# Normalizing and turning two of four batches ahead of the first score, and the other eight tiles one by one within the first batch's attention

## The chip, the cores and the metric

One core of a Trainium2 chip runs the whole program in one launch. The metric is the device time of that launch in microseconds (us), the median of several runs. The profile comes from one further execution. The engines are PE (TensorE, matrix products and transposes), DVE (VectorE), ACT (ScalarE), POOL (GpSimd) and SP (which issues the DMAs); each takes its own instructions in the order written, and they wait for each other on semaphores.

## The reference

x has 4 batches of 512 tokens with 512 channels. Three residual layers follow each other:

```python
x = x + attn(layernorm(x), weight_qkv, weight_proj)   # causal, 16 query heads in 4 groups, D = 128
x = x + xattn(layernorm(x), ctx, ctx)                 # 32 query heads of 16, 8 key heads
x = x + ffn(layernorm(x), ...)                        # 8 experts, the best 2 of each token, and a shared part
```

Only the first matters here. For each of the 4 groups, weight_qkv gives 4 query heads, one key and one value head; the scores are scaled, masked causally and put through softmax; the products with the values go through weight_proj. The layernorm is (x - mean) / sqrt(var + 1e-5) per token.

## The kernel before

Every float32 product of the first layer is made of three products of two parts, a high part (a rounded copy, made by ACT, names ending in h) and a low part (the rest, a subtraction on DVE, names ending in l): high x high, high x low, low x high.

**Layout.** res holds x as 16 tiles of 128 tokens, 4 per batch. For the products the normalized tiles must lie with channels on the partitions, so each is turned (transposed) by PE: DVE normalizes a tile into `staged`, one of four slots (`turnable`, L1674), PE turns its four blocks of 128 x 128 into a PSUM bank (`turn_tile`, L1099, through `turned`, L194), ACT copies the high part to xh (`high`, L1466), DVE writes the low part to xl (`low`, L1657). Before a tile can be normalized, its batch needs moments (L199, four BATCH_NORM_STATS2 and small steps on DVE), a power on POOL (L929) and one Newton step on DVE, the roots (L221, four small instructions).

**The start.** DVE normalizes batch 0, splits the six pieces of the first group's weights, and then goes through batches 1, 2 and 3 one by one: roots, the next batch's moments, four normalizations, four lows (`lows`, L1697; loop at L1723). PE runs the five chains (12 matmuls each) of `PROLOGUE` (L115), that is keys, values and three query heads of batch 0, with the turns of tiles 4 to 7 behind the third chain and of tiles 8 to 15 behind the fifth. Then comes the wait `pe.wait_ge(s_xl, TILES)` (L1142), for the low parts of all 16 tiles, then the turned values, then the first score.

**The attention.** Groups run one after the other, in each the 4 batches, in each 16 units: 4 heads by 4 query tiles. Unit i of a head has a score (L1123) of 128 (i + 1) columns, a maximum on DVE (L1733), an exponential on ACT (L1493), a weighing on DVE (L1741 and L1742), a turn of the probabilities on PE (L1226), their high part on ACT (L1533) and low part on DVE (L1774). After four units of a head one PV follows (L1236) with its high and low part (L1538, L1782). The next projections run in between as side work: the chains q3, k, v, q0, q1 and q2 of the next batch, and the output products y0 to y3 of the batch before. The first batch of the first group has no output products.

The order is written out by hand: `attention_steps` (L88) makes one list of operations, step by step (step s scores unit s + 1 and turns unit s - 1; the dictionary of `side_work` says at which s a chain stands), and PE, ACT and DVE all walk that same list (`group`, L1203, L1518, L1796). DVE runs a turn's low part one operation late, behind the next maximum and weighing. Chains share two PSUM banks in turn: `chain_taken` (L1148) makes a chain wait until the chain two before it has been read.

**The queues.** SP issues the loads of x and of the first group's weights at once, then wo_raw (the group's part of weight_proj, 1 MB, L714), then waits for uses in the attention before it loads the next group's weights. wo_raw is split by ACT and DVE in four pieces, `split_out` (L1527, L1711), at steps 9, 11, 13 and 15 of a group's first batch; y0 needs them at step 3 of the second.

Of the kernel before, what the change touches and what calls it, by code (L numbers as in the profile page):

```python
# [6 lines left out]
P = 128  # L7
# [22 lines left out]

SPLIT_OUT = [9, 11, 13, 15]

# [55 lines left out]
def attention_steps(first, last):  # L88

    ops = []
    for b in range(BATCH):
        plan = side_work(b, first, last)
        for s in range(UNITS + (5 if b == BATCH - 1 and last else 0)):
            score, done = b * UNITS + s + 1, b * UNITS + s - 1
            if s < UNITS and score < BATCH * UNITS + (not last):
                ops.append(("score", score))
            if b == 0 and s in SPLIT_OUT:
                ops.append(("split_out", SPLIT_OUT.index(s)))  # L100
            if b == BATCH - 1 and 2 <= s < 2 + NPROJ and not last:
                ops.append(("split_in", s - 2))
            ops += [("chain", c, b if (c, s) == ("q3", 1) else (b + 1) % BATCH) for c in plan.get(s, []) if c[0] != "y"]
            ops += [("out", int(c[1]), b if s > UNITS else b - 1) for c in plan.get(s, []) if c[0] == "y"]
            ops += START_CHAINS.get((b, s), []) if last else []
            if s <= UNITS + 1 and done % TOK_TILES == 0 and (done >= TOK_TILES or not first):
                ops.append(("pv", done // TOK_TILES - 1))
            if s <= UNITS and (done >= 0 or not first):
                ops.append(("turn", done))
            ops += START_END.get((b, s), []) if last else []  # L110
    return ops

PROLOGUE = [(0, ()), (1, ()), (2, range(4, 8)), (3, ()), (4, range(8, 16))]  # L115
N_PRE = len(PROLOGUE)


def is_chain(op):
    return op[0] == "out" or (op[0] == "chain" and op[1] != "vt")  # L120

# [11 lines left out]


def walk(place):


    c, t, k = (TOK_TILES, 1, 0) if place == FIRST else (0, 0, 0)
    for op in STEPS[place]:
        yield op, c, t, k  # L140
        c += is_chain(op)
        t += is_turn(op)
        k += is_chain(op) and op[0] == "chain"


def chains_done(g, c):

    return N_PRE - TOK_TILES + N_CHAIN * g + c + 1

# [274 lines left out]
def build(nc, x, ctx_in, w_qkv_t, w_proj_t, gate_t, w1_t, w2_t, w3_t, kinds, out):  # L424
# [11 lines left out]
    with ExitStack() as whole:  # L436
# [149 lines left out]

        with ExitStack() as come:
            staged = come.enter_context(nc.sbuf_tensor("staged", [P, QPG, SEQ], F32))
        al = sba("al", [P, QPG, SEQ], F32R)
# [118 lines left out]
        def _(sp):  # L708
            for b in range(BATCH):
                sp.dma_start(res[:, b * TOK_TILES:(b + 1) * TOK_TILES, :], x_v[b]).then_inc(s_x[b], 16)  # L710
                if b == 0:
                    for n in range(NPROJ):
                        sp.dma_start(w_raw[:, :, columns(n)], w_v[0][:, :, columns(n)]).then_inc(s_wp[n], 16)
            sp.dma_start(wo_raw[:, :, :], wo_v[0]).then_inc(s_wo, 16)  # L714
            for g in range(GROUPS - 1):
# [380 lines left out]
        def _(pe):  # L1096
            pe.wait_ge(s_cst, 6)

            def turn_tile(t):  # L1099
# [3 lines left out]
                for c in range(KC):  # L1103
                    last = turned(pe, ps[:, S_BANK + t % 4, c * P:(c + 1) * P],
                                  staged[:, t % 4, c * P:(c + 1) * P], ident[:, :])
                last.then_inc(s_xt, 1)
# [26 lines left out]
            for n, behind in PROLOGUE:  # L1133
# [6 lines left out]
                for t in behind:  # L1140
                    turn_tile(t)
            pe.wait_ge(s_xl, TILES)  # L1142
            pe.wait_ge(s_q, 2)
# [4 lines left out]
            def chain_taken(g, place, c):  # L1148
# [4 lines left out]
                elif before[0][0][0] == "out":  # L1153
                    i, b = before[0][0][1:]
                    pe.wait_ge(s_res, TILES * g + b * TOK_TILES + i + 2)
                elif before[0][0][1] == "v":
                    pe.wait_ge(s_q, N_QKV * g + N_PRE + before[0][1] + 1)
# [45 lines left out]
            def group(g, place):  # L1203
                for op, c, t, k in walk(place):
# [39 lines left out]
                    elif op[0] == "out":  # L1244
# [7 lines left out]
                        if place == LAST and b == BATCH - 2 and c % 2:  # L1252
# [210 lines left out]
        def _(act):  # L1463
            act.nop().then_inc(s_exp, 1)
            act.nop().then_inc(s_te, 1)
            def high(t):  # L1466
                act.wait_ge(s_xt, t + 1)
                act.copy(xh[:, :, t * P:(t + 1) * P],
                         ps[:, S_BANK + t % 4, :].rearrange("p (c n) -> p c n", c=KC)).then_inc(s_xh, 1)

            for t in range(TOK_TILES):
                high(t)

# [24 lines left out]
            for n, behind in PROLOGUE:  # L1498
                act.wait_ge(s_g, n + 1)
                take(n, 0, n % 2).then_inc(s_q, 1)  # L1500
                for t in behind:
                    high(t)
            act.wait_ge(s_t, 1)
# [14 lines left out]
            def group(g, place):  # L1518
                for op, c, t, k in walk(place):
# [133 lines left out]
        def _(dve):  # L1653
            dve.nop().then_inc(s_res, 1)
            dve.nop().then_inc(s_tl, 1)
            count = Count(s_dve)
            def low(t):  # L1657
                dve.wait_ge(s_xh, t + 1)
                cols = slice(t * P, (t + 1) * P)
                dve.tensor_tensor(xl[:, :, cols], ps[:, S_BANK + t % 4, :].rearrange("p (c n) -> p c n", c=KC),  # L1660
                                  xh[:, :, cols].bitcast(F32), ALU.subtract).then_inc(s_xl, 1)
# [34 lines left out]

            def lows(b):  # L1697

                for t in range(b * TOK_TILES, (b + 1) * TOK_TILES):
                    turnable(t)  # L1700

                if b in (1, 2):
                    low_chain(2 * b, 0, 0, 2 * b + 1)
                for t in range(b * TOK_TILES, (b + 1) * TOK_TILES):
                    low(t)
                if b == 1:
                    low_chain(3, 0, 1, 4)

# [19 lines left out]
            low_values(0, 1, 2)  # L1728
# [67 lines left out]
            def group(g, place, base):  # L1796
# [6 lines left out]
                for op, c, t, k in walk(place):  # L1803
# [58 lines left out]
            used = group(0, FIRST, base)  # L1862
            assert used == N_UNIT
            for g in range(1, GROUPS - 1):
# [280 lines left out]
```

## Time and profile before

| | us |
|---|---|
| median of 3 runs (lowest, highest) | 1789.67 (1785.88, 1790.28) |
| the profiled execution, its own time | 1792.72 |
| its span, first to last instruction | 1790.8 |
| PE busy, share of the span | 1696.3, 95% |
| DVE busy | 1215.4, 68% |
| ACT busy | 925.9, 52% |
| mean granted TensorE clock | 0.964 |

A busy time is the sum of the spans of an engine's instructions. PE's instructions are pipelined and overlap, so a busy PE is not PE at its peak. The granted clock is a share of full speed; it has two levels, 1.2 and 2.4 GHz, and a value between them is a mean over a stretch in which both occurred. An idle time in square brackets behind a row is that of the engine ahead of the instruction, with what ended it. Instructions of DVE and ACT in a row start a little before the one ahead has ended, so the time that one of them occupies its engine is read from start to start.

### The profile page before, as it was taken

Reading aid. Unit: us, or ns where it says so; the run is one execution under the profiler, and the core shown is the slowest. Engines: PE = TensorE matmul, PEld = TensorE weight load, DVE = VectorE, ACT = ScalarE, POOL = GpSimd, SP = SyncE. Lnnn points to the kernel's source line nnn. Section 1 sums busy time; section 2 is a strip of 40 time slices with the busy share of each in tenths; the row PEclk is TensorE's granted clock in tenths of the full one; section 3 lists DMA queues with packets and bytes.
Section 4 is the critical chain, followed back from the end, with each engine's and each line's share of the span. In section 5 each row is a group of like instructions: output and inputs, shape, how many; then the busy total and the mean of one; then the engine's idle time right before and its main releaser. Section 6 shows DMA issues by size and latency. Waiting matters only on the chain.

```text
span 1790.8 us, 26292 instructions
## 1 busy us (share of the span) xinstructions
PE 1696.3 (95%) x9497; PEld 1298.3 (72%) x9497; DVE 1215.4 (68%) x2733; ACT 925.9 (52%) x1937; POOL 182.7 (10%) x297
## 2 busy tenths in 40 slices
PE   5799999999999999988899999998899999999998
PEld 4688888888888888875533333333599999999997
DVE  6666666666666666666589899997334256676766
ACT  2444445445444444442378787876532146666641
POOL 1000000000000000020122213221104200000024
PEclk9899999999999999997699999999789999999999
DMA  4000100010000000014033444441203277877847
GB/s 153 1 1 7 30 1 25 1 36 1 25 0 19 18 24 1 1 35 94 29 94 87 131 139 136 139 137 41 99 1 118 83 256 265 293 274 279 286 143 233
DMA packets 103203, 167.20 MB, mean 93 GB/s; under 512 B 8324, under 2 KB 52356, under 8 KB 102308
## 3 DMA queue, kind: packets, MB, share of 16 engines
q1 hardware_dynamic: 97956, 148.74, 25.9%
q0 software_dynamic: 5120, 16.78, 2.8%
q8 instruction: 77, 1.26, 0.3%
q14 instruction: 50, 0.41, 0.1%
HBM read 116.15 MB, written 49.28 MB: 92 GB/s over the span
## 4 chain that ended last, share of the span: by engine, by line
PE 78%; DVE 17%; ACT 3%; issue 2%; POOL 1%; DMA 0%; POOLq 0%; ACTq 0%
PE ps L190 44%; DVE xmax L1767 9%; PE ps L196 9%; PE ps L1433 8%; PE ps L1236 7%; PE ps L1318 4%; PE ps L1188 3%; PE ps L1308 2%; DVE al L1782 1%; DVE stats L207 1%; ACT ah L1538 1%; PE ps L1369 1%; DVE ptl L1774 1%; DVE probs L1733 1%; DVE xo L1904 1%
## 5 line engine op out<-in xcount | busy, mean ns | idle before, releaser
L1767 DVE TENSOR_REDUCE xmax<-ps 128x1 f32<-128x512 f32 x512 | 320.8, 682 | 36.5 <-PE ps L1188 35.7
L1560 ACT ACTIVATE xp<-ps 128x512 f32<-128x512 f32 x512 | 273.2, 602 | 99.2 <-PE ps L1308 98.2
L1493 ACT ACTIVATE probs<-probs,nmax 128x128 f32<-128x128 f32 (+3 forms) x256 | 144.1, 563 | 160.7 <-DVE nmax L1733 160.7
L1188 PE MATMUL ps<-k,q 48*128 48x512 f32 x512 | 207.9, 485 | 7.3 <-DVE xmax L1767 4.2
L1308 PE MATMUL ps<-q,k 50*128 50x512 f32 x512 | 198.8, 474 | 5.9 <-ACT xp L1560 5.9
L1188 PEld LDWEIGHTS ps<-k,q 48*128 48x128 f32 x512 | 87.1, 194 | 144.4 <-DVE xmax L1767 114.9
L1533 ACT CAST pth<-ps 128x128 fp32r<-128x128 f32 (+3 forms) x256 | 107.0, 418 | 86.0 <-PE ps L196 86.0
L1318 PE MATMUL ps<-xp,vx 128*32 128x512 f32 x1024 | 142.3, 630 | 0.8 <-issue 0.8
L1733 DVE CUSTOM_DVE_ANT_0 probs<-ps,mask 128x128 f32<-128x128 f32 (+3 forms) x256 | 123.5, 483 | 10.0 <-PE ps L190 9.8
L1774 DVE TENSOR_TENSOR ptl<-ps,pth 128x128 fp32r<-128x128 f32 (+3 forms) x256 | 123.8, 484 | 2.0 <-ACT pth L1533 2.0
L196 PE MATMUL ps<-ident,probs 128*128 128x128 f32 x640 | 113.1, 275 | 8.7 <-DVE ptl L1774 6.6
L190 PE MATMUL ps<-w12h,x_h 128*128 128x352 f32 x568 | 121.0, 335 | 0.0
L1782 DVE TENSOR_TENSOR al<-ps,ah 128x512 fp32r<-128x512 f32 x64 | 44.3, 691 | 107.1 <-ACT ah L1538 107.1
L190 PE MATMUL ps<-w12h,x_l 128*128 128x352 f32 x568 | 116.0, 326 | 0.0
L190 PE MATMUL ps<-w12l,x_h 128*128 128x352 f32 x568 | 115.6, 326 | 0.0
L190 PE MATMUL ps<-xh,wh 128*128 128x512 f32 x384 | 111.6, 414 | 2.1 <-DVE wl L1711 2.1
L1947 DVE TENSOR_TENSOR w12l<-w_raw,w12h 128x1408 fp32r<-128x1408 f32 x56 | 90.7, 1620 | 27.8 <-ACT w12h L1591 27.8
L1742 DVE TENSOR_SCALAR probs<-probs,rinv 128x128 f32<-128x128 f32 (+3 forms) x256 | 99.5, 389 | 9.1
L1538 ACT CAST ah<-ps 128x512 fp32r<-128x512 f32 x64 | 37.6, 587 | 131.5 <-PE ps L1236 131.5
L196 PEld LDWEIGHTS ps<-ident,probs 128*128 128x128 f32 x640 | 81.7, 141 | 32.5 <-DVE probs L1742 10.3
L190 PE MATMUL ps<-xh,wl 128*128 128x512 f32 x384 | 105.1, 396 | 0.0
L1308 PEld LDWEIGHTS ps<-q,k 50*128 50x128 f32 x512 | 81.4, 194 | 31.9 <-ACT xp L1560 26.5
(188 smaller groups left out, 3553.1 us busy)
## 6 DMA issues: line engine op xcount, KB each, us to landing
w_raw<-in_w_t SPq DMA_DIRECT2D x56, 704.0 KB, 5.9
w_raw<-in_w_t SPq DMA_DIRECT2D x28, 768.0 KB, 5.8
q<-q_way SPq DMA_DIRECT2D x64, 192.0 KB, 3.2
rows_x<-w_raw SPq DMA_DIRECT2D x39, 256.0 KB, 3.4
mixed<-rows_x SPq DMA_DIRECT2D x39, 256.0 KB, 4.3
rows_y<-y_s SPq DMA_DIRECT2D x39, 256.0 KB, 5.4
q_way<-q_hi SPq DMA_DIRECT2D x32, 256.0 KB, 4.3
w_raw<-in_w_qkv_t SPq DMA_DIRECT2D x24, 256.0 KB, 2.9
```

What stands on the lines that cost most here:

```text
L190: last = pe.matmul(dst, lhs, rhs, start=(n == 0), stop=(n == len(pairs) - 1))
L196: return pe.matmul(dst, src, ident, start=True, stop=True, is_transpose=True)
L1188: pe.matmul(ps[:, bank, :], q3[rows, m % 4, h // 2, i * P:(i + 1) * P].bitcast(F32R), k3[rows, m % KV, :].bitcast(F32R), start=True, stop= ...
L1236: pv = pe.matmul(ps[:, O_BANK + h % 2, j * P:], v[:, b % 2, j, :], p[:, 4 * j:3 * j + TOK_TILES, :].rearrange("p i n -> p (i n)"), start=( ...
L1308: pe.matmul(ps[:, XST + n % 3, :], k3[rows, m % KV, t * P:(t + 1) * P].bitcast(F32R), q3[rows, m % 4, h // 2, :].bitcast(F32R), start=True ...
L1318: ins = pe.matmul(ps[VW * h:VW * (h + 1), XO, :], vx[:, n // KV % 2, n % KV, j, :], xp[:, n % 2, h, j, :], start=(j == 0), stop=(j == TOK_ ...
L1433: ins = pe.matmul(ps[:, HY + n % 2, :], lhs, rhs, start=(step.opens and m == 0), stop=(step.closes and m == len(pairs) - 1))
L1493: act.activation(probs[u % 4][:, 0:w], probs[u % 4][:, 0:w], ACT.Exp, scale=-1.0, bias=nmax[:, u % 4:u % 4 + 1], accum_out=rsum[:, u % 4:u ...
L1560: act.activation(xp[:, m % 2, h, t, :], ps[:, XST + n % 3, :], ACT.Exp, scale=X_SCALE).then_inc(s_xe, 1)
L1733: dve.tensor_tensor_reduce(probs[u % 4][:, 0:w], ps[:, S_BANK + u % 2, 0:w], mask[:, SEQ - w:], -1.0, LARGEST, ALU.add, ALU.min, nmax[:, u ...
L1767: dve.tensor_reduce(xmax[:, m % 2, h % 2, h // 2, i:i + 1], ps[:, bank, :], AX_X, ALU.max, negate=True).then_inc(s_xmax, 1)
L1774: dve.tensor_tensor(ptl[:, i:4 * i + 1:3, :], ps[:, T_BANK + (1 + t) % 2, 0:(i + 1) * P].rearrange("p (j n) -> p j n", n=P), pth[:, i:4 * ...
```

## The change

Only batches 0 and 1 are normalized and turned ahead of the first score (`EARLY_TILES`, 8). DVE's order there is written out anew: moments of batch 1 come ahead of k's low part, and the moments of batches 2 and 3 between the low parts of q0, q1 and q2. The tiles 8 to 15 follow within the first batch of the first group by three new kinds of operation in the list: `norm` (the roots of a batch), `stage` (normalize a tile) and `xt` (turn it, high part, low part), at the steps of `LATE_TILES`. An `xt` is a chain: it uses the two banks of the chains in its turn. `staged` is gone; the normalized tiles lie in wo_raw, whose first load therefore waits until all 16 high parts are made (s_xh), and the four splits of wo move to steps 13, 14 and 15 of the first batch and 0 of the second, in the first group alone.

```diff
-SPLIT_OUT = [9, 11, 13, 15]
+SPLIT_OUT = {(0, 9): 0, (0, 11): 1, (0, 13): 2, (0, 15): 3}
+FIRST_SPLIT_OUT = {(0, 13): 0, (0, 14): 1, (0, 15): 2, (1, 0): 3}
+EARLY_TILES = 2 * TOK_TILES
+LATE_TILES = {0: [("norm", 2), ("stage", 8), ("stage", 9)], 1: [("stage", 10)], 2: [("xt", 8), ("stage", 11)],
+              3: [("xt", 9), ("norm", 3), ("stage", 12)], 4: [("xt", 10), ("stage", 13)], 5: [("xt", 11), ("stage", 14)],
+              6: [("xt", 12), ("stage", 15)], 8: [("xt", 13), ("xt", 14)], 10: [("xt", 15)]}
...
             ops += [("out", int(c[1]), b if s > UNITS else b - 1) for c in plan.get(s, []) if c[0] == "y"]
+            ops += LATE_TILES.get(s, []) if first and b == 0 else []
...
-PROLOGUE = [(0, ()), (1, ()), (2, range(4, 8)), (3, ()), (4, range(8, 16))]
+PROLOGUE = [(0, ()), (1, ()), (2, range(4, EARLY_TILES)), (3, ()), (4, ())]
...
+            sp.wait_ge(s_xh, TILES)
             sp.dma_start(wo_raw[:, :, :], wo_v[0]).then_inc(s_wo, 16)
...
-            pe.wait_ge(s_xl, TILES)
+            pe.wait_ge(s_xl, EARLY_TILES)
             pe.wait_ge(s_q, 2)
             turn_v(1)
...
+                    elif op[0] == "xt":
+                        pe.wait_ge(s_xn, op[1] + 1)
+                        chain_taken(g, place, c)
+                        for j in range(KC):
+                            ins = turned(pe, ps[:, G_BANK + c % 2, j * P:(j + 1) * P],
+                                         wo_raw[:, op[1] % 4, j * P:(j + 1) * P], ident[:, :])
+                        ins.then_inc(s_g, 1)
                     elif is_chain(op):
                         n = piece_of(op[1])
+                        if place == FIRST and op[1] == "k" and op[2] >= EARLY_TILES // TOK_TILES:
+                            pe.wait_ge(s_xl, TOK_TILES * (op[2] + 1))
...
+                    elif op[0] == "xt":
+                        act.wait_ge(s_g, chains_done(g, c))
+                        high(op[1], G_BANK + c % 2)
...
             def turnable(t):
                 if t >= 4:
-                    dve.wait_ge(s_xt, t - 3)
-                normal(staged[:, t % 4, :], t).then_inc(s_xn, 1)
+                    dve.wait_ge(s_xt if t < EARLY_TILES else s_xh, t - 3)
+                normal(wo_raw[:, t % 4, :], t).then_inc(s_xn, 1)
...
             moments_of(0)
             roots_of(0)
+            turnables(0)
             lows(0)
             for n in range(NPROJ):
                 split_in(n, n + 1)
+            moments_of(1)
             low_chain(0, 0, 0, 1)
-            moments_of(1)
-            for b in range(1, BATCH):
-                roots_of(b)
-                if b < BATCH - 1:
-                    moments_of(b + 1)
-                lows(b)
+            roots_of(1)
+            turnables(1)
+            low_chain(2, 0, 0, 3)
+            lows(1)
+            moments_of(2)
+            low_chain(3, 0, 1, 4)
+            moments_of(3)
+            low_chain(4, 0, 0, 5)
             low_values(0, 1, 2)
...
+                    elif op[0] == "norm":
+                        roots(dve, count, norm, op[1] * TOK_TILES, TOK_TILES, s_pow, op[1] + 1)
+                    elif op[0] == "stage":
+                        turnable(op[1])
+                    elif op[0] == "xt":
+                        low(op[1], G_BANK + c % 2)
```

## Rows read from the trace of the kernel before

**Rows 1.** Stages: PE, PEld, DVE, ACT, POOL busy (instructions), PEclk, DMA share, GB/s.
```profile
57.00:101.00 44.00, 39.15 (x206) 32.89 (x205) 28.93 (x94) 23.25 (x64) 0.00 (x0) 0.92 0.00 1
101.00:150.00 49.00, 48.52 (x266) 41.35 (x266) 30.77 (x95) 22.07 (x60) 0.00 (x0) 1.00 0.00 1
...
63.50:70.50 7.00, 3.47 (x23) 2.69 (x21) 5.88 (x21) 4.41 (x13) 0.00 (x0) 1.00 0.00 1
70.50:75.40 4.90, 4.88 (x21) 4.09 (x22) 1.25 (x2) 0.75 (x2) 0.00 (x0) 0.65 0.00 0
75.40:85.90 10.50, 10.50 (x60) 9.00 (x60) 6.50 (x23) 6.08 (x16) 0.00 (x0) 1.00 0.01 2
```

**Rows 2.** Chain of waits at the start: start us, us, what.
```profile
29.67 2.47 DVE stats L207 x4
...
58.45 0.28 DVE probs L1733
```

**Rows 3.** Timeline ahead of the first score: start, us, engine, line [idle before <-releaser].
```profile
17.12 3.69 DVE L1711 TENSOR_TENSOR wl<-w_raw,wh 128x512 fp32r<-128x512 f32 x6
...
19.79 1.91 PE L190 MATMUL ps<-xh,wl 128*128 128x512 f32 x4
...
24.05 0.69 DVE L1685 TENSOR_TENSOR kl<-ps,kh 128x512 fp32r<-128x512 f32 x1 [3.25 <-ACT kh L1483]
...
24.66 2.46 DVE L207 BATCH_NORM_STATS2 stats<-res 128x6 f32<-128x512 f32 x4
...
28.87 0.16 DVE L226 TENSOR_TENSOR nt<-rstd 128x4 f32<-128x4 f32 x1 [1.12 <-POOL rstd L933]
...
29.30 0.60 ACT L1487 ACTIVATE qh<-ps 128x512 fp32r<-128x512 f32 x1 [2.13 <-PE ps L190]
...
32.67 1.91 DVE L1672 TENSOR_SCALAR staged<-res,mv,rstd 128x512 f32<-128x512 f32 x4
...
35.09 2.47 DVE L1660 TENSOR_TENSOR xl<-ps,xh 128x512 fp32r<-128x512 f32 x4
...
56.52 0.67 PE L196 MATMUL ps<-ident,v_t 128*128 128x128 f32 x4 [1.40 <-DVE xl L1660]
```

**Rows 4.** Timeline of the first batch's attention, DVE and PE.
```profile
64.31 0.69 DVE L1688 SCALAR_TENSOR_TENSOR ql<-ps,qh 128x512 fp32r<-128x512 f32 x1 [3.11 <-ACT qh L1487]
...
70.52 0.33 PE L1236 MATMUL ps<-pth,vh 128*128 128x128 f32 x1 [1.72 <-DVE ptl L1774]
...
74.85 0.69 DVE L1733 CUSTOM_DVE_ANT_0 probs<-ps,mask 128x512 f32<-128x512 f32 x1 [0.18 <-PE ps L190]
...
76.19 0.28 DVE L1733 CUSTOM_DVE_ANT_0 probs<-ps,mask 128x128 f32<-128x128 f32 x1
...
79.07 0.69 DVE L1685 TENSOR_TENSOR kl<-ps,kh 128x512 fp32r<-128x512 f32 x1 [1.62 <-ACT kh L1483]
...
79.67 0.41 DVE L1733 CUSTOM_DVE_ANT_0 probs<-ps,mask 128x256 f32<-128x256 f32 x1
...
79.90 1.09 PE L190 MATMUL ps<-xh,wh 128*128 128x512 f32 x4
...
81.81 0.68 DVE L1774 TENSOR_TENSOR ptl<-ps,pth 128x512 fp32r<-128x512 f32 x1
...
103.70 0.68 DVE L1774 TENSOR_TENSOR ptl<-ps,pth 128x512 fp32r<-128x512 f32 x1
104.58 0.22 PE L1236 MATMUL ps<-pth,vh 128*128 128x128 f32 x1
```

**Rows 5.** Timeline, ACT: a tile's high part and two exponentials.
```profile
13.33 0.59 ACT L1468 CAST xh<-ps 128x512 fp32r<-128x512 f32 x1 [11.12 <-PE ps L196]
...
65.64 0.72 ACT L1493 ACTIVATE probs<-probs,nmax 128x512 f32<-128x512 f32 x1 [1.21 <-DVE nmax L1733]
...
66.61 0.40 ACT L1493 ACTIVATE probs<-probs,nmax 128x128 f32<-128x128 f32 x1
```

**Rows 6.** The loads of wo_raw, all four.
```profile
DMA to landing us min/median/max: 5.0/5.3/12.5
```

More of the change, by code:

```diff
@@ L98, in attention_steps @@
                 ops.append(("score", score))
-            if b == 0 and s in SPLIT_OUT:
-                ops.append(("split_out", SPLIT_OUT.index(s)))
+            if (b, s) in (FIRST_SPLIT_OUT if first else SPLIT_OUT):
+                ops.append(("split_out", (FIRST_SPLIT_OUT if first else SPLIT_OUT)[b, s]))
             if b == BATCH - 1 and 2 <= s < 2 + NPROJ and not last:
@@ L111, in attention_steps @@
     return ops
-PROLOGUE = [(0, ()), (1, ()), (2, range(4, 8)), (3, ()), (4, range(8, 16))]
+PROLOGUE = [(0, ()), (1, ()), (2, range(4, EARLY_TILES)), (3, ()), (4, ())]
 N_PRE = len(PROLOGUE)
 def is_chain(op):
-    return op[0] == "out" or (op[0] == "chain" and op[1] != "vt")
+    return op[0] in ("out", "xt") or (op[0] == "chain" and op[1] != "vt")
 def is_turn(op):
@@ L132 @@
 assert N_CHAIN % 2 == 0 and N_TURN % 2 == 0 and N_HEAD % 2 == 0
+N_LATE = TILES - EARLY_TILES
 def walk(place):
-    c, t, k = (TOK_TILES, 1, 0) if place == FIRST else (0, 0, 0)
+    c, t, k = (TOK_TILES - N_LATE, 1, 0) if place == FIRST else (0, 0, 0)
     for op in STEPS[place]:
@@ L146, in chains_done @@
 def chains_done(g, c):
-    return N_PRE - TOK_TILES + N_CHAIN * g + c + 1
+    return N_PRE - TOK_TILES + N_LATE + N_CHAIN * g + c + 1
 def turns_done(g, t):
@@ L585, in build @@
         ah = sba("ah", [P, QPG, SEQ], F32R)
-        with ExitStack() as come:
-            staged = come.enter_context(nc.sbuf_tensor("staged", [P, QPG, SEQ], F32))
         al = sba("al", [P, QPG, SEQ], F32R)
@@ L1104, in turn_tile @@
                     last = turned(pe, ps[:, S_BANK + t % 4, c * P:(c + 1) * P],
-                                  staged[:, t % 4, c * P:(c + 1) * P], ident[:, :])
+                                  wo_raw[:, t % 4, c * P:(c + 1) * P], ident[:, :])
                 last.then_inc(s_xt, 1)
@@ L1155, in chain_taken @@
                     pe.wait_ge(s_res, TILES * g + b * TOK_TILES + i + 2)
+                elif before[0][0][0] == "xt":
+                    pe.wait_ge(s_xl, before[0][0][1] + 1)
                 elif before[0][0][1] == "v":
@@ L1465, in _, with high, early_high @@
             act.nop().then_inc(s_te, 1)
-            def high(t):
+            def high(t, bank):
+                act.copy(xh[:, :, t * P:(t + 1) * P],
+                         ps[:, bank, :].rearrange("p (c n) -> p c n", c=KC)).then_inc(s_xh, 1)
+            def early_high(t):
                 act.wait_ge(s_xt, t + 1)
-                act.copy(xh[:, :, t * P:(t + 1) * P],
-                         ps[:, S_BANK + t % 4, :].rearrange("p (c n) -> p c n", c=KC)).then_inc(s_xh, 1)
+                high(t, S_BANK + t % 4)
             for t in range(TOK_TILES):
-                high(t)
+                early_high(t)
             def split_in(n, value):
@@ L1501, in _ @@
                 for t in behind:
-                    high(t)
+                    early_high(t)
             act.wait_ge(s_t, 1)
@@ L1656, in _, with low @@
             count = Count(s_dve)
-            def low(t):
+            def low(t, bank):
                 dve.wait_ge(s_xh, t + 1)
                 cols = slice(t * P, (t + 1) * P)
-                dve.tensor_tensor(xl[:, :, cols], ps[:, S_BANK + t % 4, :].rearrange("p (c n) -> p c n", c=KC),
+                dve.tensor_tensor(xl[:, :, cols], ps[:, bank, :].rearrange("p (c n) -> p c n", c=KC),
                                   xh[:, :, cols].bitcast(F32), ALU.subtract).then_inc(s_xl, 1)
@@ L1695, in low_values, with turnables @@
                                   vh[:, b % 2, :, :].bitcast(F32), ALU.subtract).then_inc(s_tl, 1)
+            def turnables(b):
+                for t in range(b * TOK_TILES, (b + 1) * TOK_TILES):
+                    turnable(t)
             def lows(b):
                 for t in range(b * TOK_TILES, (b + 1) * TOK_TILES):
[L1700 to L1707, printed above, removed]
+                    low(t, S_BANK + t % 4)
             def split(dst, hi, raw, value):
@@ L1862, in _ @@
             used = group(0, FIRST, base)
-            assert used == N_UNIT
+            base += used - N_UNIT
             for g in range(1, GROUPS - 1):
```

## The prediction

> **What bounds the kernel now.** The change touches only the start, so I read that by stages first, then the chain of waits and the order of time inside it. From 101 us on PE is busy for 48.5 of 49 us: what is late at 101 us stays late, and what is early stays early [rows 1]. Ahead of that lie two stretches where PE is not the bound. In the first, up to the first maximum at 58.45 us, the chain of waits alternates between DVE's moments (three of 2.4 to 2.5 us, one stands), short PE chains and the turning of tiles [rows 2]: normalization runs one batch after the other, and all four batches stand ahead of the first score. The second is the first batch's attention, 57 to 101 us, where PE is busy for 39.15 and DVE for 28.93 of 44 us [rows 1]. DVE's free 15 us lie in a few long waits, the first of them 3.11 us for q3's chain, later ones for the PVs and for k [rows 4]. So the change moves work from a stretch that DVE and ACT pace into one where DVE has room, but at places that the written order sets.
>
> **Part 1: the start.** All on DVE's queue, with PE and ACT looked up where DVE waits.
> - The six splits end at 20.8 (17.12 + 3.69). DVE then stood idle for 3.25 us until kl at 24.05; now the moments of batch 1 go there. They took 3.09 (from 24.66 to 27.75, which is 28.87 less the 1.12 that DVE waited for POOL), so they end at 23.9. POOL's power takes that 1.12 again and the four steps of the roots 0.80 (28.87 to 29.67), so the four normalized tiles (1.91) are ready at 27.8 rather than 34.6 [rows 2, 3].
> - PE's first three chains do not change, nor does ACT's first qh at 29.30. With its 0.60 and the 0.69 of the low part DVE is at 30.6. PE turns tiles 4 to 7 right behind the third chain, as they are ready, and ACT's copies come at once.
> - From there DVE is continuous: four lows 2.48 (four took 2.47), moments of batch 2 3.09, low of q1 0.62, moments of batch 3 3.09, low of q2 0.62, low of v 0.62. 30.6 + 10.5 = 41.1, so the first maximum comes at about 41.2 instead of 58.45: **17.2 us earlier** [rows 2, 3]. PE is ready before that: 16 turns at 0.11, two chains of at most 3.3 (three times 1.09) and v's turns (0.67) from 29.3 on give its first score at 38 to 39 [rows 3, 4]. So the two moments still ahead of the first score cost 6.2 us on the path; they are what is late next.
> - Gone from here: two times four normalizations, turns, highs and lows. None is deleted; all are paid below. POOL's four powers keep their order, and each comes with its moments.
>
> **Part 2: the first batch.** Times are counted from the first maximum. DVE gets 8 normalizations (0.48 each in a row), 8 lows (0.62) and two roots (0.80): 10.4 us. ACT gets 8 highs (0.59): 4.7. PE gets 32 turns, four in 0.45 to 0.67 [rows 3 to 5]. The engines take their work in the order written, so the sum is made step by step.
> - Steps 0 and 1: roots of batch 2 and tiles 8 and 9 take 1.8 us and lie in DVE's 3.11 us wait for q3's chain; they cost nothing as long as q3's low part can start at 5.86, as it did (64.31) [rows 4]. Tile 10's normalization comes behind it and costs 0.48: step 2 starts at 6.96.
> - A step without a late tile occupies DVE for 1.34 (maximum 512 wide, 74.85 to 76.19); 256 and 384 wide follow each other in 2.75 (79.67 to the end of the low turn, 82.42), of which I give the first 1.2 and the second 1.54; for 128 wide I take 1.2 as its neighbour [rows 4]. A late tile adds its low and the next tile's normalization, 1.10, and a wait: ACT's high stands behind the exponential of the same step's maximum. For the 512 wide step ACT needs 0.72 + 0.59 and two hand-overs of some 0.06 after the maximum, DVE's own work there lasts 0.65 (75.54, the maximum's end, to 76.19), so DVE waits about 0.75; the others' exponentials are shorter (0.40 at 128 wide) and DVE's own work longer, so 0.3 to 0.4 [rows 4, 5]. That makes steps 2 to 4 3.2, 3.4 (with the second roots) and 2.7, and the low turn that releases the first PV comes 1.54 into step 5: 6.96 + 9.3 + 1.54 = 17.8, against 12.0 before (70.52 less 58.45, less the hand-over). **5.8 us lost.** PE's turns of tiles 8 to 11 are hidden there, since PE is the one that waits: busy for 3.47 of 7 us [rows 1].
> - Then PE goes on as it did from 70.52, with tile 12's turn (0.45 to 0.8) added, so k's low part, which began at 79.07, ends 6.7 late, at 28.0. In step 8 tiles 13 and 14 come together, and the v chain takes the accumulator bank that tile 13 leaves, so it waits for tile 13's low: a maximum of 0.34, 1.3 until ACT has its high, 0.62 for the low. v's chain starts at 30.2 against 21.45 (79.90), **8.75 lost** [rows 4]. Behind that wait on PE's queue stand the second PV and everything later.
> - Tile 15's turn adds 0.45 on PE: 9.2.
> - wo_raw now holds the staged tiles, so its load is issued only after the last high, at 38.4. Two of the four landings took 5.3 or less, the longest 12.5 [rows 6]. 38.4 + 5.3 = 43.7; ACT reaches the first split of wo at about 43.3 and has nothing urgent until q1's chain ends at about 44.1: nothing lost. Behind ACT's wait stand exponentials; without that cover it costs what the landing is late. On SP's queue only the next group's weights stand behind the wait, and they are not due before batch 3.
> - The splits of wo move to four steps in a row, 0.62 more for DVE in step 14 and in the first of batch 1. The low turn ahead of the fourth PV ended at 104.38, 0.2 ahead of that PV [rows 4], so there is little slack: I count 0.8.
> - Sum: 9.2 + 0.8 = **10.0 us lost**, against 17.2 won.
>
> The bounds of what the trace does not show. A late tile handed through three engines within a step has no row. Behind the first PV it costs nothing at best (DVE's free time takes it; nothing is taken away there, so no gain); at worst every tile costs 1.10 + 0.75, 14.8 for eight, and with 1.6 for the roots and 0.8 for the splits 17.2. I take the walk, which lies between. The q3 chain after PE's new pause can run at either clock: 0.8 won or 1.5 lost. wo_raw: 0 to 6.8.
>
> **A clock term.** In 70.50 to 75.40 the granted clock was 0.65, right behind the stretch where PE was half idle, then 1.00 [rows 1]. I keep that loss as it was. The Trainium skill ("TensorE: Matmul & The Clock Gate", section "What's actually happening") says that the throttled state is the default and activity lifts it; as PE will be idle ahead of the first PV for longer than before, by that rule the whole PV is slow, not its last part: an estimate of 0.9 us more, so 1783.4. The trace agrees as to the fall.
>
> **Sum.** 17.2 - 10.0 = 7.2 us faster. The profiled execution took 1792.72 us (span 1790.8), 3.05 above the median of 1789.67. So 1785.5 for such an execution, 1782.5 at the median. Under 0.3%, 5.4 us, is what I call no change.
>
> **Rivals.**
> - *The gaps take more* (16%). DVE's free time covers all behind the first PV, so only the 5.8 us stay lost: 11.4 faster, 1778.3. For it: PE, not DVE, paced 75 to 101 us (10.5 of 10.5 us busy up to 85.9 [rows 1]). Against: the v chain's wait for tile 13's bank is in the order.
> - *Each tile is paid in full* (21%). The upper bound, 17.2 lost for 17.2 won: 1789.7. For it: three engines pass a tile on in sequence, and there are two accumulator banks. A late wo_raw ends in the same place (6.8 of the 7.2 gone). Against: steps 0 and 1 have a real gap.
> - *TensorE stays slow through the first batch* (6%). If PE's gaps between late tiles keep the clock at 1.2 GHz, the chains k, v, q0, q1 and q2 take 2.4 us more each (three times 1.91 as at 19.79 instead of 1.09 as at 79.90 [rows 3, 4]): 12 us, so 4.8 slower, 1794.5. It turns the sign from the third such chain on. The 0.65 speaks for it; against it that the clock stood at 1.00 as soon as PE was continuously busy, from 75.4 on [rows 1]. The Trainium skill, same page, section "HAM oscillation", says that repeated waits bring the slow clock back again and again; one fall agrees, a repetition within the batch no row here shows.
> - That the late tiles hold up what reads them is excluded by the order: batch 2's k chain comes a whole batch later.
>
> **Chances.** The forecast has 57%, with a range of its own of 1779.5 to 1786. Three quarters of it lie beyond 5.4 us; with the first rival that is 0.60 for faster. The rest of the forecast and most of the second rival give 0.33 for no change; the third, with a little of the second, 0.07 for slower. The range for 8 in 10 reaches over the first two rivals: 1777 to 1790.
>
> **What would show it.** The first maximum at about 41 us, with two moments ahead of it that lie among the lows; the first PV about 18 us behind the first maximum; DVE's lows of the late tiles waiting for ACT's highs, 0.3 to 0.8 each; v's chain waiting for a low part, some 30 behind the first maximum; ACT not standing at the first split of wo. From batch 1 on all is shifted by one amount. The prediction is wrong if the first maximum comes after 44, if ACT waits for wo_raw by over 2 us, or if the clock is below 0.8 behind the k chain.

## The result and the profile after

The changed kernel takes 1779.46 us (median of 16 runs), the kernel before 1789.43 (16 runs): a ratio of 0.9953, 95% interval 0.9940 to 0.9967, or 8.4 us less (6 to 10.7); the two medians alone are 10.0 apart. Forecast were 7.2 us less and a median of 1782.5. The two profiled executions are 13.7 us apart, 1777.1 against 1790.8 us of span; why that is more than the change does is settled below.

The stages of the changed kernel, columns as in [rows 1] (its lines of code stand 11 to 28 lines further down, since the code grew):

```profile
39.00:97.00 58.00, 49.14 (x248) 40.76 (x249) 41.42 (x128) 29.11 (x77) 0.01 (x1) 0.89 0.05 19
101.00:150.00 49.00, 48.52 (x263) 41.21 (x262) 30.69 (x96) 22.16 (x60) 0.00 (x0) 1.00 0.00 1
50.50:57.60 7.10, 2.97 (x12) 2.44 (x11) 6.47 (x21) 3.93 (x11) 0.00 (x0) 0.76 0.00 1
57.60:62.30 4.70, 4.65 (x19) 4.04 (x20) 1.78 (x4) 0.90 (x3) 0.00 (x0) 0.64 0.00 0
62.30:75.00 12.70, 11.71 (x69) 9.89 (x68) 8.26 (x26) 6.67 (x17) 0.00 (x0) 1.00 0.00 1
```

From its first maximum to the start of its fourth PV the first batch's attention now takes 57.8 us instead of 46.1 (58.45 to 104.58 in [rows 2] and [rows 4]), and it begins 19.4 us earlier. From 101 us on PE is as busy as it was. In the 7 us ahead of the first PV DVE is busy for 6.47 of 7.1 us and PE for 2.97: DVE paces that stretch. The clock is at 0.76 in these 7 us, where [rows 1] has 1.00; over the first PV it is at 0.64 (0.65 in [rows 1]), and behind it full, as it was.

The start in the changed kernel's timeline, answering [rows 3]:

```profile
20.55 2.47 DVE L219 BATCH_NORM_STATS2 stats<-res 128x6 f32<-128x512 f32 x4
...
27.63 0.60 ACT L1512 ACTIVATE qh<-ps 128x512 fp32r<-128x512 f32 x1 [2.14 <-PE ps L202]
...
28.86 2.48 DVE L1688 TENSOR_TENSOR xl<-ps,xh 128x512 fp32r<-128x512 f32 x4
...
31.26 2.46 DVE L219 BATCH_NORM_STATS2 stats<-res 128x6 f32<-128x512 f32 x4
...
34.84 2.46 DVE L219 BATCH_NORM_STATS2 stats<-res 128x6 f32<-128x512 f32 x4
...
39.03 0.28 DVE L1761 CUSTOM_DVE_ANT_0 probs<-ps,mask 128x128 f32<-128x128 f32 x1
```

The moments of batch 1 lie where DVE stood idle; those of batches 2 and 3 lie one behind the other among the lows and are the last long pieces ahead of the first maximum (39.03; 41.2 was forecast). The first batch of the changed kernel, answering [rows 4] (the first row is a stage, with the clock over q3's chain):

```profile
40.00:43.00 3.00, 3.00 (x9) 2.49 (x8) 2.79 (x12) 0.75 (x3) 0.00 (x0) 0.50 0.00 0
...
46.00 0.69 DVE L1716 SCALAR_TENSOR_TENSOR ql<-ps,qh 128x512 fp32r<-128x512 f32 x1 [2.98 <-ACT qh L1512]
...
49.11 0.69 DVE L1688 TENSOR_TENSOR xl<-ps,xh 128x512 fp32r<-128x512 f32 x1 [0.62 <-ACT xh L1489]
...
54.91 0.69 DVE L1688 TENSOR_TENSOR xl<-ps,xh 128x512 fp32r<-128x512 f32 x1 [0.28 <-ACT xh L1489]
...
57.65 0.33 PE L1249 MATMUL ps<-pth,vh 128*128 128x128 f32 x1 [3.21 <-DVE ptl L1802]
...
64.32 0.69 DVE L1688 TENSOR_TENSOR xl<-ps,xh 128x512 fp32r<-128x512 f32 x1 [0.62 <-ACT xh L1489]
...
67.55 0.63 PE L208 MATMUL ps<-ident,wo_raw 128*128 128x128 f32 x4 [0.51 <-DVE kl L1713]
...
69.62 1.19 PE L202 MATMUL ps<-xh,wh 128*128 128x512 f32 x4 [0.48 <-DVE xl L1688]
...
83.29 0.62 ACT L1552 CAST woh<-wo_raw 128x512 fp32r<-128x512 f32 x1 [0.39 <-DMA wo_raw<-in_w_proj_t]
...
91.17 0.52 PE L208 MATMUL ps<-ident,probs 128*128 128x128 f32 x3 [0.45 <-DVE ptl L1802]
...
92.61 0.63 PE L208 MATMUL ps<-ident,probs 128*128 128x128 f32 x4 [0.56 <-DVE vl L1722]
...
96.86 0.33 PE L1249 MATMUL ps<-pth,vh 128*128 128x128 f32 x1 [0.34 <-DVE ptl L1802]
```

The lows of the late tiles wait for ACT's highs (0.62, 0.28, 0.62), the v chain waits for a low part (69.62, that is 30.6 behind the first maximum; 30.2 was forecast), and the load of wo_raw costs 0.39 on ACT, which stands idle then. The three PE waits from 91 us on come from the splits of wo, now in four steps in a row; the run pieces, below, shows it. q3's low part stands 7.0 us behind the first maximum, where 5.9 was counted on: q3's chain ran at a granted clock of 0.50.

### The profile page after: what moved, and what is told of

It is laid out like the page before. It is cut to its first block, busy times and chain, and to the rows that moved or that the text cites. A ratio compares the mean times of both kernels' runs of the same rounds, so it can differ in the third digit from the quotient of the medians.

```text
span 1777.1 us, 26294 instructions
## 1 busy us (share of the span) xinstructions
PE 1686.8 (95%) x9497; PEld 1292.6 (73%) x9497; DVE 1214.5 (68%) x2733; ACT 924.8 (52%) x1937; POOL 181.8 (10%) x297
## 4 chain that ended last, share of the span: by engine, by line
PE 77%; DVE 17%; ACT 3%; issue 2%; POOL 1%; DMA 0%; POOLq 0%; ACTq 0%
PE ps L202 43%; DVE xmax L1795 9%; PE ps L1455 8%; PE ps L208 8%; PE ps L1249 7%; PE ps L1340 4%; PE ps L1201 3%; PE ps L1330 2%; DVE al L1810 1%; ACT ah L1563 1%; DVE stats L219 1%; PE ps L1391 1%; DVE probs L1761 1%; DVE ptl L1802 1%; DVE xo L1938 1%
## 5 line engine op out<-in xcount | busy, mean ns | idle before, releaser
L208 PEld LDWEIGHTS ps<-ident,probs 128*128 128x128 f32 x640 | 81.6, 141 | 34.2 <-DVE probs L1770 11.4
L202 PE MATMUL ps<-kh,qh 128*128 128x128 f32 (+3 forms) x256 | 102.0, 398 | 3.4 <-DVE nmax L1761 3.4
```

The costliest lines, as they stand in the source:

```text
L202: last = pe.matmul(dst, lhs, rhs, start=(n == 0), stop=(n == len(pairs) - 1))
L208: return pe.matmul(dst, src, ident, start=True, stop=True, is_transpose=True)
```

## Experiments

The quick reading of each trace: the first maximum; how long behind it the low part of the first and fourth PV begin (`al`); and when SP issues the load of ctx that opens the cross-attention (`ctx_s`), by which the shift of the whole first layer is read. From the fourth PV's low part to that load lie 681.6 to 682.9 us in the twelve traces, so a shift read there is uncertain by about 1 us. The ratio is to the kernel before.

| kernel | first maximum | first PV's low, behind it | fourth | load of ctx | ratio (95%) |
|---|---|---|---|---|---|
| before | 58.45 | 15.5 | 48.9 | 789.9 | 1 |
| before, again | 58.37 | 15.2 | 47.6 | 787.6 | one run |
| after | 39.03 | 22.6 | 60.7 | 782.5 | 0.9953 (0.9940 to 0.9967) |
| after, again | 40.39 | 22.2 | 61.0 | 783.1 | 0.9964 (0.9946 to 0.9981) |
| no_late | 39.48 | 16.2 | 50.5 | 771.7 | 0.9893 (0.9868 to 0.9918) |
| low_later | 39.51 | 18.8 | 61.3 | 782.4 | 0.9962 (0.9943 to 0.9982) |
| moments3 | 37.08 | 23.1 | 61.1 | 780.8 | 0.9944 (0.9924 to 0.9964) |
| vfirst | 38.90 | 22.1 | 59.0 | 779.4 | 0.9970 (0.9953 to 0.9988) |
| pieces | 39.13 | 22.6 | 59.2 | 780.0 | 0.9968 (0.9948 to 0.9988) |
| combo | 36.84 | 22.9 | 58.2 | 776.7 | 0.9935 (0.9911 to 0.9959) |
| combo_low | 36.77 | 19.5 | 57.4 | 776.8 | 0.9932 (0.9910 to 0.9955) |
| hold3 | 38.05 | 19.5 | 54.8 | 775.7 | 0.9921 (0.9901 to 0.9941) |

The intervals are 2 to 5 us to each side, so differences of 1 to 3 us between variants are read from the traces; the times only bear out the large ones.

**The same two kernels again.** Edit: none.

> The changed kernel once more, unaltered, for a second trace and as the base of the others. Theory (the gain is made in the first 100 us and only carried on): the first maximum at 39 us and the fourth PV of the first batch at 97 us again, the kernel 7 to 9 us faster than before, and the extra 6.5 us that the first two traces show between the load of the second context (782.5 against 789.9) and the load of the gate weights (1264.6 against 1278.5) come and go between executions: the stretch between these two loads lasts anything from 481 to 490 us whatever the kernel. Rival (the earlier start also speeds the cross-attention): that stretch is 482 us each time in the changed kernel.

> The kernel before once more, unaltered, for a second trace. Theory (what the change does is done by the fourth PV and is then carried): first maximum at 58.5 and the low part of the fourth PV at 107.3 again, the load of the second context within 1.5 us of 789.9, so 6 to 8.5 us behind the 782.5 and 783.1 of the changed kernel's two traces, while the stretch from there to the load of the gate weights may differ from 488.6 by several us. Rival (the first trace of it was late by itself): the load at 785 or earlier.

The load of ctx and the load of the gate weights behind the cross-attention, in the kernel before, before again, after, and after again:

```profile
L728 SPq DMA_DIRECT2D ctx_s<-in_ctx x1: 367/367/367, 789.9 to 789.9; - x1
L876 SPq DMA_DIRECT2D gate_s<-in_gate_t x1: 368/368/368, 1278.5 to 1278.5; - x1
```
```profile
L728 SPq DMA_DIRECT2D ctx_s<-in_ctx x1: 368/368/368, 787.6 to 787.6; - x1
L876 SPq DMA_DIRECT2D gate_s<-in_gate_t x1: 368/368/368, 1278.7 to 1278.7; - x1
```
```profile
L739 SPq DMA_DIRECT2D ctx_s<-in_ctx x1: 368/368/368, 782.5 to 782.5; - x1
L887 SPq DMA_DIRECT2D gate_s<-in_gate_t x1: 368/368/368, 1264.6 to 1264.6; - x1
```
```profile
L739 SPq DMA_DIRECT2D ctx_s<-in_ctx x1: 368/368/368, 783.1 to 783.1; - x1
L887 SPq DMA_DIRECT2D gate_s<-in_gate_t x1: 368/368/368, 1277.9 to 1277.9; - x1
```

Between the two loads lie 488.6 and 491.1 us before, 482.1 and 494.8 after: the same changed kernel differs by 12.7 us from itself there. The rival is out: the cross-attention is not faster, it varies between executions, and the first pair of profiles flattered the change by 6.5 us. What the change does is the shift at the load of ctx: 4.5 to 7.4 us over the four pairs, mean 6.0. The second trace of before is 2.3 us ahead of the first there, more than the 1.5 expected; 1.4 of it stand at the fourth PV's low part already (105.92 and 107.30), since the first PV ran at the higher clock (1.00 from 70.50 to 75.40, where [rows 1] has 0.65). The expected 481 to 490 us was too narrow, and after again was 6.4 us faster than before (0.9964) instead of 7 to 9, with its first maximum 1.4 us later than expected.

The stretch between the two loads goes with the clock. Over the twelve traces it is shortest, 482.1 us, at a mean granted clock of 0.94, 483.7 to 488.6 in the six at 0.92 or 0.93, and 490.9 to 494.8 in the five at 0.91. In the two traces of after PE was busy there for 436.1 and 449.4 us, as far apart as the stretches; DVE (396.8 and 397.9) and ACT (321.6 and 322.0) hardly differ.

**no_late.** It prices the late tiles alone.

```diff
-LATE_TILES = {0: [("norm", 2), ("stage", 8), ("stage", 9)], 1: [("stage", 10)], ...
+LATE_TILES = {}
...
-            sp.wait_ge(s_xh, TILES)
+            sp.wait_ge(s_xh, EARLY_TILES)
...
-                toks = slice(b * SEQ, (b + 1) * SEQ)
+                toks = slice(b % 2 * SEQ, (b % 2 + 1) * SEQ)
...
```

> Leaves out roots, normalization, turn, high and low part of tiles 8 to 15; the projections of batches 2 and 3 read the tokens of batches 0 and 1 in their place, and the load of wo_raw waits for 8 high parts only. It prices the late tiles by themselves. Theory (what the late tiles cost is the lateness of the fourth PV, 11.7 us against the kernel before): the fourth PV comes 46 to 48 us behind the first maximum, as before the change (46.1), at about 85 to 87 us, and the time is 10 to 12 us below the changed kernel, 18 to 19.5 below the kernel before. Rival (DVE's and PE's gaps take most of them, and the lateness is made by the later splits or the slow clock): only 3 to 6 us below the changed kernel.

The low parts of the third and fourth PV and, between them, the splits of wo in DVE's timeline:

```profile
76.58 0.69 DVE L1806 TENSOR_TENSOR al<-ps,ah 128x512 fp32r<-128x512 f32 x1 [1.23 <-ACT ah L1559]
79.47 0.69 DVE L1731 TENSOR_TENSOR wol<-wo_raw,woh 128x512 fp32r<-128x512 f32 x1 [0.86 <-ACT woh L1548]
81.45 0.69 DVE L1731 TENSOR_TENSOR wol<-wo_raw,woh 128x512 fp32r<-128x512 f32 x1
84.86 0.69 DVE L1731 TENSOR_TENSOR wol<-wo_raw,woh 128x512 fp32r<-128x512 f32 x1 [0.32 <-ACT woh L1548]
89.98 0.69 DVE L1806 TENSOR_TENSOR al<-ps,ah 128x512 fp32r<-128x512 f32 x1 [1.82 <-ACT ah L1559]
```

The same two low parts in the kernel before and in the changed kernel:

```profile
95.87 0.69 DVE L1782 TENSOR_TENSOR al<-ps,ah 128x512 fp32r<-128x512 f32 x1 [1.22 <-ACT ah L1538]
...
107.30 0.69 DVE L1782 TENSOR_TENSOR al<-ps,ah 128x512 fp32r<-128x512 f32 x1 [1.20 <-ACT ah L1538]
```
```profile
86.31 0.69 DVE L1810 TENSOR_TENSOR al<-ps,ah 128x512 fp32r<-128x512 f32 x1 [1.07 <-ACT ah L1563]
...
99.70 0.69 DVE L1810 TENSOR_TENSOR al<-ps,ah 128x512 fp32r<-128x512 f32 x1 [1.82 <-ACT ah L1563]
```

Up to the third PV the batch runs nearly as before the change (37.1 behind the first maximum, 37.4 and 36.1 before). The fourth PV begins at 87.14, 47.7 behind the first maximum and so at the upper end of the expected 46 to 48 (46.1 before). What it falls back by lies between the two: from the third low part to the fourth it is 11.4 us in both traces of before, and 13.4 in no_late, with no late tile, and in both traces of after. So the loss has two parts: 13.4 less 11.4, **2.0 us for the splits**, and 60.7 and 61.0 less 50.5, **10.2 to 10.5 us for the late tiles**. The second part holds the clock too: the first PV takes 2.0 us to PE's next instruction in no_late and 3.2 and 3.7 in the traces of after. The load of ctx says 10.8 to 11.4 for the tiles. The rival's 3 to 6 us is out.

**low_later.**

```diff
                     elif op[0] == "xt":
-                        low(op[1], G_BANK + c % 2)
+                        held.append((op[1], G_BANK + c % 2))
...
+                    if held and op[0] == "score":
+                        for tile in held:
+                            low(*tile)
+                        held = []
```

> DVE makes the low part of a late tile one step later, behind the next step's maximum, weighing and low turn, when ACT's high part is long done. Theory (a late tile costs DVE its 1.1 us of work and in addition the wait for ACT's high, 0.62 + 0.28 + 0.18 + 0.62 and so on in the trace, some 2 us ahead of the first PV and 3 in all): the first PV comes 1 to 2 us earlier behind the first maximum (17.1 instead of 18.7), while the lows pushed into later steps hold the v chain's bank longer, so the end gains 0 to 2 us. Rival (only the work counts, the waits are covered by other work): first PV unchanged within 0.3 us.

The first PV's low part on DVE, and the v chain on PE, in its timeline:

```profile
58.27 0.69 DVE L1810 TENSOR_TENSOR al<-ps,ah 128x512 fp32r<-128x512 f32 x1 [1.84 <-ACT ah L1563]
```
```profile
69.38 1.19 PE L202 MATMUL ps<-xh,wh 128*128 128x512 f32 x4 [2.32 <-DVE xl L1688]
...
71.90 1.91 PE L202 MATMUL ps<-xl,wh 128*128 128x512 f32 x4
```

The first PV begins 2.7 us sooner (55.43, 15.9 behind the first maximum; 17.1 was expected) and its low part 3.9: the hand-over waits are gone, tile 10's low part stands behind the low turn that releases the PV instead of ahead of it, and this PV ran at full clock (1.00 from 55.30 to 57.70). Then PE waits 1.59 us for the bank of k's chain and 2.32 instead of 0.48 for that of the v chain, which begins 29.9 behind the first maximum, only 0.7 ahead of after. The rest was lost to the clock: the v chain took 4.2 us instead of 2.9, at a granted clock of 0.50 from 71.00 to 73.60. So the end is no earlier (61.3), in part because the wait turned into others and in part because of the clock. combo_low, below, gives back most of the gain with the clock at 1.00 from the first PV on.

**moments3.**

```diff
-            moments_of(3)
...
+            ops += [("late_moments", 3)] if first and (b, s) == (0, 1) else []
             ops += [("chain", c, b if (c, s) == ("q3", 1) else (b + 1) % BATCH) for c in plan.get(s, []) if c[0] != "y"]
...
```

> The moments of batch 3 move from ahead of the first score into DVE's wait for q3's chain in step 1 (2.98 us idle in the changed kernel's trace). Theory (the two moments stand on the path at 3.0 us each, and the wait for q3's chain is free time): first maximum 3 us earlier, at about 36 us, q3's low part as long behind it as it was (6.9 us, at most 0.5 more), and 2.5 to 3 us off the time, 1776 to 1777 beside a changed kernel of 1779.5. Rival (PE's clock or its chains then set the start, so that the wait is only moved): first maximum earlier but q3's low part later by the same amount, no gain.

DVE around q3's low part in its timeline:

```profile
40.97 2.47 DVE L220 BATCH_NORM_STATS2 stats<-res 128x6 f32<-128x512 f32 x4
...
43.97 0.68 DVE L1717 SCALAR_TENSOR_TENSOR ql<-ps,qh 128x512 fp32r<-128x512 f32 x1
```

The moments fill the wait: q3's low part follows without idle time, 6.9 behind the first maximum (7.0 and 6.0 in the traces of after). The first maximum is 2.0 to 3.3 us earlier than in these, the load of ctx 1.7 to 2.3. Counted from ACT's first qh, which takes out the scatter of the start, the first maximum comes 9.1 us behind it instead of 11.4 in both traces of after: 2.3 us, somewhat less than the 3 expected, since DVE now waits 0.54 us for q2's high part ahead of the first score.

**vfirst and pieces.**

```diff
-              6: [("xt", 12), ("stage", 15)], 8: [("xt", 13), ("xt", 14)], 10: [("xt", 15)]}
+              6: [("xt", 12), ("stage", 15)], 8: [("xt", 13)], 9: [("xt", 14)], 10: [("xt", 15)]}
```
```diff
-            sp.wait_ge(s_xh, TILES)
-            sp.dma_start(wo_raw[:, :, :], wo_v[0]).then_inc(s_wo, 16)
+            for n in range(QPG):
+                sp.wait_ge(s_xh, TILES - QPG + n + 1)
+                sp.dma_start(wo_raw[:, n, :], wo_v[0][:, n, :]).then_inc(s_wq[n], 16)
...
-FIRST_SPLIT_OUT = {(0, 13): 0, (0, 14): 1, (0, 15): 2, (1, 0): 3}
+FIRST_SPLIT_OUT = {(0, 9): 0, (0, 11): 1, (0, 13): 2, (0, 15): 3}
...
```

> Tile 14's turn moves from step 8, ahead of the v chain, to step 9, behind it. The v chain then takes the bank that k's chain leaves, whose low part is made before. Theory (the v chain's start, and with it the second PV, is set by the low part of tile 13): PE's two waits there (0.51 us ahead of tile 14's turn, 0.48 ahead of v) are gone, the v chain starts about 1 us earlier behind the first maximum, the low part of the second PV at 35.2 to 35.7 instead of 36.2, and the attention ends 0.5 to 1 us earlier (load of the second context at 781.5 to 782.5). Rival (the second PV is set by its own low turns): no change there.

> wo_raw is loaded in four pieces of 256 KB, each as soon as the tile that lay in its slot has its high part, and the four splits stand at steps 9, 11, 13 and 15 of the first batch again. Theory (of the 11.7 us lost, some 1.8 us come from the splits in four steps in a row, which hold up a low turn, v's low part and the low turn ahead of the fourth PV, 0.45 + 0.56 + 0.34 on PE, not from the late tiles): the low part of the fourth PV comes at 58.8 to 59.5 behind the first maximum instead of 60.7, the attention ends 1.3 to 1.8 us earlier. Rival (the splits then cost the same in steps 9 to 13, which the late tiles have already made late): within 0.5 us.

PE's start of the v chain in the first; PE's waits from 84 us to the fourth PV and the low parts of the third and fourth PV in the second:

```profile
67.11 1.09 PE L202 MATMUL ps<-xh,wh 128*128 128x512 f32 x4
```
```profile
84.00 0.33 PE L1251 MATMUL ps<-pth,vh 128*128 128x128 f32 x1 [0.16 <-DVE ptl L1806]
87.86 0.63 PE L208 MATMUL ps<-ident,v_t 128*128 128x128 f32 x4 [0.39 <-DVE ptl L1806]
```
```profile
86.83 0.69 DVE L1814 TENSOR_TENSOR al<-ps,ah 128x512 fp32r<-128x512 f32 x1 [1.38 <-ACT ah L1567]
...
98.30 0.69 DVE L1814 TENSOR_TENSOR al<-ps,ah 128x512 fp32r<-128x512 f32 x1 [1.21 <-ACT ah L1567]
```

With v ahead of tile 14 the v chain starts 28.2 behind the first maximum instead of 30.6, and 1.7 to 2.1 us are left of that at the fourth PV, about twice what was expected (against the first trace of after, 0.5 of it stood at the first PV's low part already, ahead of the edit). With the splits spread out again the waits of 0.45, 0.56 and 0.34 are gone, third and fourth low part are 11.5 us apart instead of 13.4, as before the change, and the fourth PV gains 1.5 to 1.9 in all. Both rivals fall by the traces; the load of ctx comes 2.5 to 3.7 us sooner than in the traces of after. The times cannot show this: their ratios (0.9970 and 0.9968) are no better than after's 0.9953, with intervals wider than the effect.

**combo, combo_low and hold3.** combo is moments3, vfirst and pieces together; combo_low adds low_later; hold3 adds it for three tiles alone:

```diff
+                        if op[1] < EARLY_TILES + 3:
                             held.append((op[1], G_BANK + c % 2))
+                        else:
+                            low(op[1], G_BANK + c % 2)
```

> Three edits together: moments of batch 3 in the wait for q3's chain, tile 14 behind the v chain, wo_raw in pieces. Theory (they act in different places and add): the load of the second context comes 3.5 to 5 us earlier than in the changed kernel (778 to 779), the kernel 11 to 13 us below the one before. Rival (each only moves a wait to the next): 1.5 to 2.5 us, as the moments alone.

> The same three edits, and the low part of a late tile one step later. By itself that brought the first PV's low part 3.9 us forward (18.8 instead of 22.6 behind the first maximum) and lost it again at the second (37.1 instead of 36.2). Theory (it was lost because the v chain waits for the bank whose low part now comes one step later; with v ahead of tile 14 it takes k's bank): the second PV's low part at 32 to 33.5, the load of the second context at 774.5 to 776.5, 14 to 16 us below the kernel before. Rival (DVE's work fills the steps anyhow, so that the later lows push the second PV whatever bank v takes): the same as the three edits without it, within 1 us.

> The three edits together (moments of batch 3 in q3's wait, tile 14 behind v, wo_raw in pieces), and the low part one step later for tiles 8, 9 and 10 alone. With all tiles late k's chain waited 1.6 us for tile 11's bank and q0's 1.6 us for tile 14's (58.92 and 72.69 in that trace). Theory (the hand-over wait is worth saving ahead of the first PV, and the chains' banks must not be held behind it): low part of the first PV at 19.5 to 20.5 behind the first maximum, of the fourth at 55 to 56.5, load of the second context at 774 to 775.5, 14 to 16 us below the kernel before. Rival (what is gained ahead of the first PV is taken back by another wait each time): 776.5 to 777 again.

The three edits nearly add. The load of ctx stands at 776.7, 5.8 to 6.4 us ahead of after, more than the rival's 1.5 to 2.5 and than the theory's own 3.5 to 5. Counted from ACT's first qh, the fourth PV's low part gains 4.8 to 5.2 us, where the three runs by themselves gain 5.1 to 6.3 in sum. combo_low failed as its rival said, 776.8: the first PV's low part is 3.4 us sooner, but k's and q0's chains now wait 1.59 us each (at 58.92 and 72.69) for banks whose lows are held back, and 0.8 of it is left at the fourth. In hold3 they don't wait. The first PV's low part and the lows of the late tiles ahead of it in hold3's timeline:

```profile
48.92 0.68 DVE L1693 TENSOR_TENSOR xl<-ps,xh 128x512 fp32r<-128x512 f32 x1
...
51.97 0.68 DVE L1693 TENSOR_TENSOR xl<-ps,xh 128x512 fp32r<-128x512 f32 x1
...
54.56 1.28 DVE L1693 TENSOR_TENSOR xl<-ps,xh 128x512 fp32r<-128x512 f32 x2
...
57.53 0.69 DVE L1814 TENSOR_TENSOR al<-ps,ah 128x512 fp32r<-128x512 f32 x1 [1.24 <-ACT ah L1568]
```

The lows wait for nothing, the first PV's low part stands at 19.5, and the fourth at 54.8 instead of 58.2. Of the 3.4 us that the first PV's low part gains against combo, 1.9 lie ahead of the PV and 1.5 in the PV itself, which ran at a granted clock of 1.00 here and at 0.50 in its first 2 us in combo. The load of ctx shows only 1.0 us against combo, 775.7 (774 to 775.5 was expected): this execution's first maximum came 1.2 us later, and the stretch from the fourth PV's low part to that load was 1.2 longer. At 0.9921 (0.9901 to 0.9941), 14 us below the kernel before, hold3 is the best of those that compute everything; against after's 0.9953 the intervals just touch, but the load of ctx is 6.8 to 7.4 us ahead.

## Why the prediction was right

**The start.** Won were 19.4 us between the first traces of the two kernels and 18.0 between the second, 17.2 forecast. The order of events was the one forecast, and from ACT's first qh to the first maximum it took 11.4 us in both traces of after (11.9 forecast). That qh stays at 29.30 was an accident of one trace: it came at 27.63 and 28.98 after, and at 27.99 in the second trace of before. In the kernel before that moved next to nothing (58.45 and 58.37), since the moments set the end; now it is carried into the first maximum (39.03 and 40.39).

**The first batch.** The walk held step by step up to the v chain:

| behind the first maximum | before | forecast | after | after, again |
|---|---|---|---|---|
| first PV begins | 12.1 | 17.8 | 18.6 | 17.7 |
| k's low part begins | 20.6 | 27.3 | 27.7 | 28.0 |
| v chain begins | 21.5 | 30.2 | 30.6 | 30.9 |
| fourth PV begins | 46.1 | 56.1 | 57.8 | 58.2 |

In all 11.7 and 12.1 us were lost against the first trace of before, where 10.0 was forecast. The bound "each tile in full" (17.2) and the rival of 5.8 were both off, though the median of 1779.46 is nearer to that rival's 1778.3 than to the forecast's 1782.5: it is the traces that decide between them. no_late shows 10.2 to 10.5 for the tiles where the walk had 9.2; the difference is of the size of what the low clock cost (below).

**The mis-sized term** is the splits of wo. The prediction put them at 0.8; they cost 2.0 between the third and the fourth PV, as no_late shows without a late tile, and pieces gets it back there. I had counted one low turn held up ahead of the fourth PV and left out the two waits ahead of it: a turn behind its low part and a turn behind v's low part (0.45 and 0.56 on PE). That the sum still came close is luck: the start won 0.8 to 2.2 us more than counted and the first batch lost 1.7 to 2.1 more. By the traces the change is worth 6.0 us in the mean of the four pairs, by the times 8.4 and 6.4.

**wo_raw's load** was as forecast: issued at 77.8, 38.8 behind the first maximum (38.4 forecast), 0.39 us of waiting on ACT, none on PE.

**TensorE's clock.** It was 0.64 over the first PV and 1.00 from there on in the first batch, so the rival of a slow clock is out: with PE at work without a pause the clock came back, as the condition against it said. It did not come back as soon as PE was continuously busy: in [rows 1] PE is busy for 4.88 of the 4.90 us in which the clock is at 0.65. In the second trace of after the whole first PV ran at 0.50 (58.07 to PE's next instruction at 61.76, 3.7 us), as the prediction has it by the rule of the Trainium skill ("TensorE: Matmul & The Clock Gate", section "What's actually happening"). In the first trace its first matmuls were still at 1.00 (57.65 to 58.20) and the rest at 0.51, 3.2 us in all. In the first trace of before the PV took 2.6 by the same reading, so this cost 0.6 and 1.1 us, where 0.9 was estimated and left out of the sum. PE had waited 3.2 and 4.5 us ahead of this PV; where the low parts are held back it waited 0.8 to 1.3, and the PV ran at 1.00.

The low clock came back more than once within the batch, which the prediction, going by one fall, had no row for. The kernel before has an earlier stretch of it, over q3's chain:

```profile
58.80:63.50 4.70, 4.70 (x16) 3.94 (x17) 1.73 (x8) 1.67 (x6) 0.00 (x0) 0.70 0.00 0
```

In the first trace of after the clock is at 0.50 from 40.40 to 44.50, over q3's chain and behind PE's wait of 3.4 us for the first maximum, at 0.50 again from 52.00 to 54.00, and then over the first PV, with stretches at 1.00 between. q3's low part came 1.1 us later than counted in the first trace and 0.2 in the second, within the 1.5 that the prediction named as a bound.

**What stays open.** That the cross-attention takes from 482 to 495 us in executions of one kernel goes with the granted clock there; why the clock differs was not tried, and the forecast of the median could not have held it.

## What to carry to other kernels

Work moved out of a serial start into a stage with idle time is paid at the places where the written order puts it: walk the one engine that paces the stage step by step, and count the hand-over between engines as well as the work. A wait taken away ahead of one consumer came back at the next user of the same accumulator bank, so after each such edit ask which chain takes that bank next. Where two profiles differ by more than the times do, find the point behind which they run in parallel, read the gain there, and use a second trace of each kernel to see how far that reading scatters.

## What was unexpected of the hardware

The moment from which the first chains' matmuls run fast differs between executions: four of them take 1.9 to 2.0 us up to about 23 us in the first trace of before, up to about 20 in the first of after, and about 1.1 from the first chain on in vfirst. ACT's first qh came between 27.49 and 29.30 us in twelve traces whose first three chains are the same. That this is TensorE's clock is read from the durations; the granted clock that the profile gives from 17 to 23 us is 1.00 in these three traces. The first PV of the kernel before stood at a granted clock of 0.65 in one execution and of 1.00 in the next, behind the same waits. The stretch from the load of ctx to that of the gate weights took 482.1 to 494.8 us in two executions of one kernel, more than the whole effect of the change.
